# An adaLN block with a six-layer window transformer: engine loops replaced by 96 frames written out

### Which function is being tuned?

```python
x = x + ga * attention(layernorm(x) * (1 + ca) + sa)
h = layernorm(x) * (1 + cb) + sb
for i in range(6):
    t = shift_tokens(h); q, k, v = split(t @ Wqkv[i])          # 128 -> 3 * 1024
    q, k = rotary(l2norm(q) * qs[i]), rotary(l2norm(k) * ks[i])
    h = local_attention(q, k, v) @ Wo[i] + h                    # windows of 32, look back 32
    t = shift_tokens(h); a, g = split(layernorm(t) @ W1[i] + b1[i])
    h = (a * gelu(g)) @ W2[i] + b2[i] + h
return x + gb * h
```

### What was edited?

The frames of all layers are written out on the four compute engines, so that `L`, `f` and `q` are plain numbers in every frame; the same is done with the loops of the queue engine, SP. The set-up loop of eight iterations ahead of the frames stays. No data movement, operation or order within a frame is changed.

```diff
             def layer_frames(L):
-                for f in range(AHEAD):
+                for f in range(B):
                     frame(L * B + f, f, L)
-                with eng.Fori(0, B - 1 - AHEAD) as j:
-                    frame(L * B + j + AHEAD, j + AHEAD, L)
-                frame(L * B + (B - 1), B - 1, L)
-
-            layer_frames(0)
-            with eng.Fori(1, DEPTH) as L:
+
+            for L in range(DEPTH):
                 layer_frames(L)
...
-                with sp.Fori(AHEAD, B - 1) as j:
+                for j in range(AHEAD, B - 1):
                     bands(q + j, 0)
                     bands(q + j, 1)
                 bands(q + (B - 1), 0)
...
-            layer_loads(0)
-            next_qkv(1)
-            bands(B - 1, 1)
-            with sp.Fori(1, DEPTH - 1) as L:
+            for L in range(DEPTH):
                 layer_loads(L)
-                next_qkv(L + 1)
+                if L < DEPTH - 1:
+                    next_qkv(L + 1)
                 bands(L * B + (B - 1), 1)
-            layer_loads(DEPTH - 1)
-            bands(DEPTH * B - 1, 1)
```

### What does the profiler show before the change?

One profiled execution on the slowest core, in us unless ns is written; L12 is line 12 of the kernel. 1 busy time (PEld: TensorE's weight loads), 2 busy tenths in 40 slices (PEclk: granted clock), 3 DMA queues, 4 the chain that ended last, 5 costly groups with the idle time before them and its releaser, 6 DMA issues.

```text
span 3688.6 us, 160196 instructions
## 1 busy us (share of the span) xinstructions
PE 3395.5 (92%) x64546; PEld 2430.2 (66%) x64546; DVE 2717.3 (74%) x3960; ACT 2418.8 (66%) x4539; POOL 2463.3 (67%) x2110
## 2 busy tenths in 40 slices
PE   4558999999999989999999999998999998999996
PEld 2435677776777766677766677776677776677775
DVE  4557777777777767777776777776777786777774
ACT  2335677766677766677776677776677776677774
POOL 1116777776677766677776777776677776677773
PEclk8779999999999999999999999999999999999998
DMA  2002222232222222222222222222222223222221
GB/s 77 0 0 58 63 54 63 54 81 62 62 58 58 59 80 55 57 59 57 61 65 78 55 59 59 56 70 73 53 64 53 64 55 86 58 53 64 54 63 47
DMA packets 143491, 216.12 MB, mean 59 GB/s; under 512 B 30862, under 2 KB 44316, under 8 KB 143260
## 3 DMA queue, kind: packets, MB, share of 16 engines
q1 hardware_dynamic: 143260, 212.86, 21.9%
HBM read 21.90 MB, written 2.10 MB: 7 GB/s over the span
## 4 chain that ended last, share of the span: by engine, by line
PE 82%; issue 7%; DVE 7%; ACT 3%; POOL 1%; DVEq 0%; ACTq 0%; POOLq 0%
PE gp L985 16%; PE po L1036 10%; PE zp L1043 9%; PE gp L988 9%; PE simp L1015 7%; PE tp L996 6%; PE po L1023 5%; PE gp L1059 4%; DVE prod L762 4%; PE zp L1073 3%; PE gp L1062 3%; PE tp L1067 2%; PE simp L1008 2%; PE zp L1055 2%; ACT sq L527 2%
## 5 line engine op out<-in xcount | busy, mean ns | idle before, releaser
L395 POOL TENSOR_TENSOR rsum<-prod 128x512 f32<-128x512 f32 x768 | 977.6, 1277 | 438.4 <-DVE prod L762 426.1
L762 DVE TENSOR_TENSOR prod<-gp,tables 128x1024 f32<-128x1024 f32 x768 | 932.2, 1221 | 84.9 <-ACT sq L527 53.6
L403 POOL TENSOR_TENSOR rsum<-rsum,rn 128x1024 f32<-128x1024 f32 x384 | 728.5, 1908 | 293.6 <-DVE rn L785 293.6
L985 PE MATMUL gp<-wqkv,yT 128*128 128x512 f32 x1536 | 815.2, 613 | 47.1 <-issue 28.4
L527 ACT ACTIVATE sq<-gp 128x512 f32<-128x512 f32 x768 | 460.1, 599 | 158.1 <-PE gp L985 155.5
L996 PEld LDWEIGHTS tp<-ident,rsum 128*128 128x128 f32 x3072 | 363.0, 142 | 269.1 <-issue 109.1
L409 POOL TENSOR_TENSOR pr<-pr,pinv 128x1024 f32<-128x1024 f32 x192 | 365.7, 1905 | 187.2 <-DVE pinv L808 174.9
L996 PE MATMUL tp<-ident,rsum 128*128 128x128 f32 x3072 | 474.5, 277 | 6.3 <-POOL rsum L403 3.7
L769 DVE TENSOR_REDUCE n<-sq 128x16 f32<-128x1024 f32 x384 | 464.2, 1209 | 0.0
L1036 PEld LDWEIGHTS po<-pT,vw 64*64 64x64 f32 x24576 | 383.2, 135 | 121.3 <-issue 109.7
L1036 PE MATMUL po<-pT,vw 64*64 64x32 f32 x24576 | 407.9, 220 | 33.4 <-issue 33.4
(11 more groups left out here) (231 smaller groups left out, 5117.6 us busy)
## 6 DMA issues: line engine op xcount, KB each, us to landing
vw<-v SPq DMA_DIRECT2D x1152, 128.0 KB, 2.3
vw<-v SPq DMA_DIRECT2D x576, 64.0 KB, 2.0
wqkv<-in_L_ffn_Wqkv SPq DMA_DIRECT2D x24, 256.0 KB, 2.9
wqkv<-in_L_ffn_Wqkv SPq DMA_DIRECT2D x6, 512.0 KB, 3.6
wo<-in_L_ffn_Wo SPq DMA_DIRECT2D x24, 128.0 KB, 3.1
out<-x SPq DMA_DIRECT2D x4, 512.0 KB, 4.5
w<-in_L_ffn_W SPq DMA_DIRECT2D x6, 341.0 KB, 3.2
b1r<-in_L_ffn_b SPq DMA_DIRECT2D x6, 341.0 KB, 3.9
```

What stands on the lines that cost most here:

```text
L395: nc.gpsimd.tensor_tensor(rsum[:, c].rearrange("p (h x d) -> p h x d", x=2, d=DH // 2), straight, crossed[:, :, ::-1, :], ALU.add).then_in ...
L403: nc.gpsimd.tensor_tensor(both, both, rn[:, 2 * i * HPC:(2 * i + 2) * HPC, None].to_broadcast([P, 2 * HPC, DH]), ALU.mult).then_inc(rot_do ...
L762: nc.vector.tensor_tensor(prod[:, c % 2].rearrange("p (w h d) -> p w h d", w=2, d=DH), G[c % 2][:, None, :].to_broadcast([P, 2, CH]).rearr ...
L985: last = mm(G[c % 2], yT[:, s, 0:P], wqkv[:, CHUNK_COL[c]:CHUNK_COL[c] + CH], start=True, stop=True)
```

### How long did it take before?

| | |
|---|---|
| median of 3 runs | 3689.8 us (3682.72 to 3691.1) |
| the profiled execution's own time | 3690.88 us |
| its span in the profile | 3688.6 us |
| PE busy (matmul) | 3395.5 us, 92%, 64546 matmuls |
| PEld busy (weight load) | 2430.2 us, 66%, 64546 loads |
| DVE, ACT, POOL busy | 74%, 66%, 67% |
| mean granted TensorE clock | 0.969 |
| chain that ended last | PE 82%, issue 7%, DVE 7%, ACT 3%, POOL 1% |
| DMA queue q1, data | 212.86 MB, 21.9% of 16 engines |
| DMA queue q8, instructions | 167 packets, 2.74 MB, 0.3% |
| DMA queue q14, instructions | 64 packets, 0.52 MB, 0.0% |

### Did it help?

Change in run time: +2.0%.

| | before | after |
|---|---|---|
| median | 3686.3 us (4 runs) | 3758.4 us (4 runs, 3751.94 to 3767.86) |
| ratio, 95% interval | | 1.0204 [1.0167, 1.0241] |
| profiled execution, its span | 3690.88, 3688.6 us | 3751.94, 3750.1 us |
| mean granted TensorE clock | 0.969 | 0.972 |
| PE busy | 3395.5 us | 3399.3 us |

The kernel is 72 us slower; between the two profiled executions it is 61.5 us (3750.1 - 3688.6). PE does the same matmuls in nearly the same busy time; what grew is its idle time, from 293.1 us (3688.6 - 3395.5) to 350.8 us. First the page after: the busy line and the DMA queues.

A forecast was written before the change was run, and what follows sets the result against it. TensorE was taken to bound the kernel. Removed branches and jumps, about -60 us, and fresh code with what follows its gaps, +145 us, gave +85 us, or 3775 us, range 3715 to 3880 us.

The forecast's parts named there:

- The main cause: In TensorE's dense runs of small matmuls, bodies run for the first time wait for instructions: 66 x 1.76 = 116 us added.
- The way to the other side: Issue gaps come from fetching restarting after a branch and vanish without branches: about 3600 us; faster by over 0.2%: 0.10.
- The jumps back at the end of a layer: Four jumps on TensorE go, each about 12 us with what follows it: 48 us saved.
- The inner loop's branches, and what follows a gap: Removing 66 inner branches saves 11 us; what comes after gaps, factor 1.25, raises the fresh-code cost to +145 us.
- cheaper register work on them is worth nothing: In mid-layer frames VectorE, ScalarE and GpSimd have slack, so saving register work there gains nothing.

### Why was the prediction right in its sum, and where a step of it failed?

The prediction was 3775 us in a range of 3715 to 3880; the kernel took 3758.4 us, 72 us more than before.

**The main cause: right, and shown.** I said that TensorE would wait for its own code in the dense runs of small matmuls (128 independent ones in a row), in every frame body that is not a repeat of a loop. With TensorE alone written out the kernel took 3809.0 us, 120 us more, with 509 code transfers of 16 KB in place of 167 and 163 us of issue gaps in the dense runs in place of 58 us. With all other engines written out and TensorE left alone it had 167 transfers, 60 us of gaps, and was faster. The kernel is slower because TensorE's code, once written out, is fetched again for every frame. The term was 66 bodies (the frames that were repeats) x 1.76 us = 116 us; the gaps grew by 104 us in the changed kernel, and they are now 1.64 us a body (162.0 / 99, the 96 frames and three that drain the pipeline).

**The way to the other side: refuted.** It said that the gaps belong to a restart after a branch and that a stream without branches is fetched in time. The written-out stream had three times the gaps, and each ended 2.3 to 2.8 us after the start of a code transfer. A run with a body of two frames in place of one in TensorE's inner loop, registers and loops kept, had 587 transfers and took 4121.7 us. So a body of one frame stays with the engine and one of two frames does not. The Trainium skill ("Runtime: NRT & Kernel Launch", Instruction fetch mechanics) gives TensorE 128 KiB for code; the run agrees. One frame is some 86 KB (8.34 MB over about 97 frames' worth of code, an estimate, since the three tail frames are partial), two are 172 KB. The same section of the Trainium skill names code-fetch stalls at branches as a reason for kernels to prefer full unrolling. For the jumps back over a whole layer that agrees (below), but for the loop that fits it does not: 3633 us with the inner loop kept, 3758 us without.

**The jumps back at the end of a layer: a little small.** I took 12 us each, 48 us. With the six layers written out and the inner loop kept on all engines, the kernel took 3633.1 us, 56 us less (the jumps of all engines, not TensorE's alone). About half of that was the clock: the first projections after a jump had taken 2.07 us in place of 1.12, and the mean granted clock rose from 0.969 to 0.977.

**The inner loop's branches, and what follows a gap: together close.** I had -11 us for the branches and +145 us for the gaps with a factor of 1.25 for what follows, so +134 us. From the kernel with the inner loop kept to the one fully written out it is 3758.4 - 3633.1 = 125 us. The gaps in the dense runs grew by 110 us between the two (from 51.7 to 162.0), and the busy time of the same matmuls by 31 us (from 692.2 to 722.7), what the clock does to them included: 141 us, a factor of 1.28. So the term had its right size. The 125 us are less than that because they are net of VectorE's gain in the inner loop, which I had not counted.

**The step that failed: "cheaper register work on them is worth nothing".** That was said of VectorE, ScalarE and GpSimd, because all three have idle time. It holds for ScalarE and GpSimd: written out together with the queue engine they gave 3685.4 us, within 0.2% of before. It fails for VectorE: written out alone it gave 3638.8 us, 50 us less than before. VectorE was idle 26% of the span, but in each pass of the inner loop its first product came late: behind the jump back it stood still for 0.21 to 0.37 us, waiting for nothing that the profile shows, and TensorE's third projection of the frame waits for that product. That this gap is the place is read from the traces; the branch and the register work behind it were not separated. All such issue time ahead of VectorE's products was 26.0 us in 69 gaps before and 0.3 us with VectorE written out. The product then started 2.44 us into the frame in place of 2.83 us, and in the middle of a layer a frame took 33.26 us in place of 33.66 us, 29 us over the 72 frames of the inner loops. The waits for products ahead of the projections fell by a further 10.8 us; the other 10 us of the gain were not traced.

The row "PE gp L1059 <- DVE prod L762: 18.8, 92, 0.2" in the trace of before points at a hand-over of 0.20 us in 92 of the 96 frames, and it vanished with VectorE written out. But it is not the gain: TensorE was already ahead by 0.40 us 7.4 us into the frame, and right behind the wait, at 22 us, it was ahead by the same 0.40 us.

So the sum came within 17 us of the time in part by luck. Split by loop, the terms held: -56 us for the outer loop where I had -48, and +125 us for the inner one where I had +134. Split by engine, two misses went against each other: with TensorE alone written out the kernel was 120 us slower, where I had 85 us and all of it on TensorE, and writing out the other engines as well, counted as nothing, took 51 us off that (3809.0 to 3758.4 us).

### What carries over to other kernels?

Before writing a loop out, count the instruction transfers on each side of the loop in the trace: a body that is fetched once and repeats without transfers is worth keeping on the engine that bounds the kernel, above all where it issues long runs of small matmuls (here 128 in 1.46 to 2.07 us). Jumps over more code than stays with the engine are the ones to remove. Choose per engine: here the gains were in the outer loop (56 us) and in VectorE's stream (50 us), and the loss in TensorE's inner loop; a kernel that takes the first two and leaves the third was not tried, and the two gains overlap in part (the waits for products ahead of the projections fell in both). An engine with much idle time can still be on the path at one hand-over in each pass. The row that showed it here was that engine's own issue time, with one gap in each pass; the wait of 0.2 us in each frame on the bounding engine's side was worth nothing. Two frames laid side by side, instruction by instruction, tell the one from the other.

### What did the runs show of the hardware that was not expected?

- TensorE's code comes in transfers of 16 KB, and a transfer begins so late that a dense run stops: in the changed kernel a transfer took 1.04 us (median), the restart came some 2.4 us after its start and 1.4 us after its end. Code is not fetched far ahead even where nothing branches.
- Code that was run stays: in the kernel before, 330 us of the inner loop had one transfer on the queue that brings TensorE's code, and the kernel with all loops gone had 49. A body of one frame, some 86 KB, stays; one of two frames did not.
- In the dense runs a gap costs more than it shows: with the gaps 104 us longer, the busy time of the same matmuls was 30 us longer, with the mean of one unchanged at 0.22 us.
- The granted clock was 0.977 without jumps and with 49 short gaps, 0.969 with four jumps of 4 to 5.5 us and 48 short gaps, and 0.944 with over thirty jumps and 188 short gaps. It does not follow the short gaps alone: with no jumps on TensorE it was 0.972 with 151 of them, and 0.965 with 143 of them and TensorE alone written out. The executions of one kernel differ by as much as 0.007, so the step from 0.969 to 0.972 says nothing.
